# The first expert layer of a four-stage kernel on one core: tokens sorted by chunk of four experts, 11 pairs of tile and chunk in place of eight chunks over all tokens

## What was changed

For each batch, the tokens with their normalised form, the code of their expert and their place are scattered to DRAM in the order of their chunk (four indirect stores by GpSimd), and read back sorted. A sorted batch of four tiles and eight chunks has at most 11 pairs of tile and chunk that meet, and TensorE works on these 11 pairs, each of 128 tokens. Which tile and chunk a pair has is computed by VectorE and read into registers by TensorE, ScalarE and SyncE. SyncE loads the first weights of each pair from DRAM, as 11 loads. The place travels with the token to the end, so no order is restored. The result stays in token-major form, and the transposes back are gone. The diff, cut to its core:

```diff
+ROW0 = 2 * D + 2
+CODE, PLACE = 2 * D, 2 * D + 1
+PAIRS = NJ + NC0 - 1
...
+            def load_by_chunk(b):
+
+                sp.wait_ge(sem["pairs_ready"], b + 1)
+                if b:
+                    sp.wait_ge(sem["h_psum"], PAIRS * b)
+                for i in range(PAIRS):
+                    c = sp.value_load(pair_chunk[0:1, b, i:i + 1], min_val=0, max_val=NC0 - 1)
+                    sp.dma_start(w1_own[:, i:i + 1], w1_in[:, bass.ds(c, 1)]).then_inc(sem["w1_own_loaded"], 16)
+                    if i == PAIRS // 2:
+                        if b:
+                            sp.wait_ge(sem["xc_ready"], b)
+                        sp.wait_ge(sem["chunks_sorted"], 16 * NJ * (b + 1))
+                        sp.dma_start(xs0[:], by_chunk[b].rearrange("(t p) d -> p t d", p=P)).then_inc(
+                            sem["by_chunk_loaded"], 16)
+
+            for b in range(NB):
+                load_by_chunk(b)
...
+                if b is not None:
+
+                    pool.wait_ge(sem["pos0_ready"], b + 1)
+                    for j in range(NJ):
+                        nc.gpsimd.indirect_dma_start(
+                            out=by_chunk[b], out_offset=bass.IndirectOffsetOnAxis(ap=pos0[:, b, j:j + 1], axis=0),
+                            in_=row0[:, b % 2, j], in_offset=None).then_inc(sem["chunks_sorted"], 16)
...
-                def hidden(k):
-                    if B:
-                        evacuate(ht[:, k], bank[2 + k % 2][:], "h_psum", NC0 * b + k + 1, "h_ready",
-                                 ACT.Relu, bias=A1["b1"][:, k:k + 1])
+                def hidden(*pairs):
+                    if not B:
+                        return
+                    for i in pairs:
+                        c0 = act.value_load(pair_chunk[0:1, b, i:i + 1], min_val=0, max_val=NC0 - 1)
+                        evacuate(ht[:, i % 4], bank[2 + i % 2][:, 0:P], "h_psum", PAIRS * b + i + 1, "h_ready",
+                                 ACT.Relu, bias=A1["b1"][:, bass.ds(c0, 1)])
...
+                    nc.vector.tensor_copy(row0[:, a % 2, :, CODE], mc0[:])
+                    nc.vector.tensor_copy(row0[:, a % 2, :, PLACE], C["place"][:, a * NJ:(a + 1) * NJ])
+                    link(tt(upto0[:, :, 1:NC0], spread(mc0[:], 2, NC0 - 1),
+                            spread(C["desc0"].rearrange("p (c e) -> p c e", e=4)[:, 1:NC0, 0], 1, NJ), ALU.is_gt), "B")
+                    tt(oc0[:], upto0[:, :, 1:NC0 + 1], upto0[:, :, 0:NC0], ALU.subtract).then_inc(
+                        sem["chunks_known"], 1)
+
+                def places0():
+
+                    dve.wait_ge(sem["rank_psum0"], b + 1)
+                    link(tt(mine0[:], bank[2][:, RK0].rearrange("p (j c) -> p j c", j=NJ), oc0[:], ALU.mult), "B")
+                    with nc.allow_low_precision("whole numbers below 512"):
+                        reduce(pos0[:, b], mine0[:], ALU.add).then_inc(sem["pos0_ready"], 1)
+
+                def pairs0():
+
+                    tt(crossed[:], spread(C["steps"][:, 1:NJ], 2, NC0 - 1),
+                       spread(bank[2][:, CT0][:, 1:NC0], 1, NJ - 1), ALU.is_ge).then_inc(sem["ranks_read0"], 1)
+                    dve.wait_ge(sem["ranks_read0"], b + 1)
+                    link(reduce(event[:], crossed[:], ALU.add), "E")
+                    link(tt(happened[:], event_of[:], spread(event[:], 1, PAIRS), ALU.is_gt), "E")
+                    link(reduce(pair_tile_f[:], happened[:], ALU.add), "E")
+                    nc.vector.tensor_copy(pair_tile[:, b], pair_tile_f[:])
+                    tt(pair_chunk[:, b], C["slots"][:, 0:PAIRS], pair_tile_f[:], ALU.subtract).then_inc(
+                        sem["pairs_ready"], 1)
+
+                def experts0():
+
+                    dve.wait_ge(sem["by_chunk_loaded"], 16 * (b + 1))
+                    nc.vector.tensor_copy(place_s[:, b], xs0[:, :, PLACE])
+                    if b:
+                        dve.wait_ge(sem["oht_psum"], b)
                     for j in range(NJ):
-                        last = tt(oh0[:, j], spread(cd0[:, j], 1, 4), spread(spread(mc0[:, j:j + 1], 2, E0)[:, 0], 1, 4),
-                                  ALU.is_equal)
+                        last = nc.vector.tensor_scalar(oh0[:, j], desc4[:], xs0[:, j, CODE:CODE + 1], None, ALU.is_equal)
                     last.then_inc(sem["onehot_ready0"], 1)
...
-                def up0(k):
+                def ranks0():
+
+                    at = bank[2][:, RK0]
+                    pe.wait_ge(sem["chunks_known"], b + 1)
+                    mm(at, before[:], flat(oc0[:]), True, False)
+                    for j in range(NJ - 1):
+                        mm(at[:, (j + 1) * NC0:], ones[:], spread(oc0[:, j], 1, NJ - 1 - j), False, False)
+                    for j in range(NJ):
+                        mm(at, ones[:], spread(upto0[:, j, 0:NC0], 1, NJ), False, j == NJ - 1)
+                    for j in range(NJ):
+                        last = mm(bank[2][:, CT0], ones[:], upto0[:, j, 0:NC0], j == 0, j == NJ - 1)
+                    last.then_inc(sem["rank_psum0"], 1)
+
+                def sorted0():
+
+                    pe.wait_ge(sem["by_chunk_loaded"], 16 * (b + 1))
+                    for j in range(NJ):
+                        last = nc.tensor.transpose(bank[3][:, cols(j)], xs0[:, j, D:2 * D], ident)
+                    last.then_inc(sem["xts_psum"], 1)
+
+                def experts0():
+
+                    pe.wait_ge(sem["onehot_ready0"], b + 1)
+                    pe.wait_ge(sem["ranks_read0"], b + 1)
+                    oht_psum = bank[2][:, 0:SEQ // 2].bitcast(BF16)
+                    for j in range(NJ):
+                        last = nc.tensor.transpose(oht_psum[:, cols(j)], flat(oh0[:, j]), ident_b[:])
+                    last.then_inc(sem["oht_psum"], 1)
+
+                def bias0():
+
+                    if b:
+                        pe.wait_ge(sem["xc_ready"], b)
+                    pe.wait_ge(sem["oht_ready"], b + 1)
+                    for j in range(NJ):
+                        mm(bank[4][:, cols(j)], oht[:, cols(j)], b2_split[:], j == 0, False)
+                    pe.wait_ge(sem["xts_ready"], b + 1)
+                    pe.wait_ge(sem["w1_own_loaded"], 16 * PAIRS * (b + 1))
+
+                def up0(*pairs):
 
                     if not B:
                         return
-                    if k == 0:
-                        pe.wait_ge(sem["oht_ready"], b + 1)
-                    if k >= 2:
-                        pe.wait_ge(sem["h_ready"], NC0 * b + k - 1)
-                    mm(bank[2 + k % 2][:], w1[:, k], xt_b[:, b % 2], True, False)
-                    mm(bank[2 + k % 2][:], flat(notsel[:, k * 4:(k + 1) * 4]), oht[:, b % 2], False, True).then_inc(
-                        sem["h_psum"], 1)
-
-                def down0(k):
+                    for i in pairs:
+                        t = pe.value_load(pair_tile[0:1, b, i:i + 1], min_val=0, max_val=NJ - 1)
+                        c0 = pe.value_load(pair_chunk[0:1, b, i:i + 1], min_val=0, max_val=NC0 - 1)
+                        if i >= 2:
+                            pe.wait_ge(sem["h_ready"], PAIRS * b + i - 1)
+                        mm(bank[2 + i % 2][:, 0:P], w1_own[:, i], xt_s[:, bass.ds(t * P, P)], True, False)
+                        mm(bank[2 + i % 2][:, 0:P], flat(notsel[:, bass.ds(c0 * 4, 4)]), oht[:, bass.ds(t * P, P)], False, True
+                           ).then_inc(sem["h_psum"], 1)
+
+                def down0(*pairs):
+
                     if not B:
                         return
-                    if k == 0 and CC:
-                        pe.wait_ge(sem["xc_ready"], b)
-                    pe.wait_ge(sem["h_ready"], NC0 * b + k + 1)
-                    mm(bank[4][:], w2[:, k], ht[:, k], k == 0, False)
+                    for i in pairs:
+                        t = pe.value_load(pair_tile[0:1, b, i:i + 1], min_val=0, max_val=NJ - 1)
+                        c0 = pe.value_load(pair_chunk[0:1, b, i:i + 1], min_val=0, max_val=NC0 - 1)
+                        pe.wait_ge(sem["h_ready"], PAIRS * b + i + 1)
+                        last = mm(bank[4][:, bass.ds(t * P, P)], ht[:, i % 4], flat(w2[:, bass.ds(c0, 1)]), False,
+                                  i == PAIRS - 1)
+                        if i == PAIRS - 1:
+                            last.then_inc(sem["y_psum0"], 1)
...
-                up0(4)
-                down0(3)
                 probs_t1(0)
-                up0(5)
+                if B:
+                    sorted0()
                 if DD:
                     ranks1()
                 spare(10, 11)
                 probs_t1(1)
+                if B:
+                    experts0()
                 scores1(3)
                 spare(4)
                 values1(0)
-                down0(4)
+                if B:
+                    bias0()
+                up0(0, 1)
                 if A:
                     pe.wait_ge(sem["probs_ready0"], a + 1)
```

(91 more changed lines are left out.)

46 lines of the change are left out of this document (23 added, 23 removed).

## The computation

```python
x = x + L0_xattn(layernorm(x), ctx, mask)      # stage A
x = x + L0_ffn(layernorm(x))                   # stage B
x = x + L1_xattn(layernorm(x), ctx, ctx)       # stage C
x = x + L1_ffn(layernorm(x))                   # stage D, 8 experts of width 512

def L0_ffn(x):                                 # x: (2048, 128)
    routed_idx = argmax(x @ router_w.T + router_b)          # 32 experts
    def expert_mlp(w1, b1, w2, b2):                         # w1 128x32, w2 32x128
        h = relu(x @ w1 + b1)
        return relu(h @ w2 + b2)
    y_all = vmap(expert_mlp)(weights1, bias1, weights2, bias2)
    return y_all[routed_idx, arange(n)]
```

## Where the time went without the edit

| what | value |
| --- | --- |
| time, median of 3 runs | 283.96 us (283.28 to 284.28) |
| span of the profiled execution | 282.5 us |
| TensorE (PE) busy in it | 228.3 us, 81% |
| VectorE (DVE) busy | 162.6 us, 58% |
| ScalarE (ACT) busy | 111.5 us, 39% |
| GpSimd (POOL) busy | 91.5 us, 32% |
| chain that ended last | PE 64%, DVE 20%, ACT 5%, POOL 3%, DMA 2% |

### One profiled run, no edit

One profiled execution on the slowest core, in us unless ns is written; L12 is line 12 of the kernel. 1 busy time (PEld: TensorE's weight loads), 2 busy tenths in 40 slices (PEclk: granted clock), 3 DMA queues, 4 the chain that ended last, 5 costly groups with the idle time before them and its releaser, 6 DMA issues.

```text
span 282.5 us, 4329 instructions
## 1 busy us (share of the span) xinstructions
PE 228.3 (81%) x1264; PEld 161.0 (57%) x1264; DVE 162.6 (58%) x563; ACT 111.5 (39%) x210; POOL 91.5 (32%) x107
## 2 busy tenths in 40 slices
PE   0783279977999987899969998678999696999970
PEld 0362154434455762456744556455888595899960
DVE  3697740346745679377657365493866584255540
ACT  1101012332345433425423335335665354477730
POOL 4047200121301114301346025053362477145451
PEclk9998557999999999999997999999999979799996
DMA  6992000000000000000020007244010044223300
GB/s 210 414 424 114 0 0 2 0 0 0 0 2 0 2 0 2 0 0 0 2 76 0 0 19 206 71 115 112 26 62 25 5 139 131 74 79 95 81 14 0
DMA packets 9975, 17.68 MB, mean 63 GB/s; under 512 B 1857, under 2 KB 7621, under 8 KB 9698
## 3 DMA queue, kind: packets, MB, share of 16 engines
q1 hardware_dynamic: 7314, 8.18, 9.7%
q10 hardware_dynamic: 720, 5.55, 4.8%
q0 software_dynamic: 1920, 3.69, 4.1%
HBM read 12.01 MB, written 6.31 MB: 65 GB/s over the span
## 4 chain that ended last, share of the span: by engine, by line
PE 64%; DVE 20%; ACT 5%; issue 3%; POOL 3%; DMA 2%; SPq 0%; ACTq 0%; DVEq 0%; POOLq 0%
PE bank L893 56%; PE bank L903 6%; DMA pk<-pack 2%; POOL kblk L312 1%; DVE xn_c L633 1%; DVE sh L538 1%; DVE max L541 1%; DVE xn_d L633 1%; PE bank L949 1%; DVE st_B L622 1%; DVE st_A L622 1%; ACT pt L403 1%; DVE x_b L538 1%; POOL pn L368 1%; DVE xn_b L633 1%
## 5 line engine op out<-in xcount | busy, mean ns | idle before, releaser
L331 POOL DMA_INDIRECT out<-x_a x30 | 29.5, 982 | 40.4 <-DVE x_a L644 38.4
L893 PE MATMUL bank<-xt_b,w 128*128 128x512 f32 x64 | 36.4, 652 | 2.8 <-ACT oht L403 2.8
L893 PE MATMUL bank<-ht,w 128*128 128x512 f32 x64 | 33.2, 603 | 0.0
L403 ACT ACTIVATE ht<-bank,pk 128x512 f32<-128x512 f32 x32 | 21.9, 683 | 22.4 <-PE bank L893 22.3
L541 DVE TENSOR_REDUCE max<-bank 128x16 f32<-128x512 f32 x20 | 13.6, 681 | 21.9 <-PE bank L893 21.8
L381 POOL DMA_INDIRECT sorted_tokens<-row,pos x16 | 15.9, 991 | 16.9 <-DVE pos L658 12.4
L444 ACT ACTIVATE ex<-sh 128x512 f32<-128x512 f32 x16 | 10.1, 630 | 26.9 <-DVE sh L538 26.7
L893 PEld LDWEIGHTS bank<-vblk,pt 128*128 128x128 f32 x128 | 15.9, 193 | 3.5 <-ACT pt L403 2.0
L893 PEld LDWEIGHTS bank<-xt_b,w 128*128 128x128 f32 x64 | 11.6, 204 | 10.7 <-issue 7.9
L893 PE MATMUL bank<-vblk,pt 128*128 128x36 f32 x128 | 15.9, 270 | 1.6 <-ACT pt L403 1.6
L403 ACT ACTIVATE pt<-bank 128x512 f32<-128x512 f32 x20 | 11.8, 591 | 13.1 <-PE bank L903 13.1
(11 more groups left out here) (207 smaller groups left out, 510.7 us busy)
## 6 DMA issues: line engine op xcount, KB each, us to landing
slot_in<-sorted_tokens SPq DMA_DIRECT2D x30, 128.5 KB, 2.0
fc<-fc_in ACTq DMA_DIRECT2D x1, 2048.0 KB, 10.6
proj<-proj_in ACTq DMA_DIRECT2D x1, 2048.0 KB, 15.7
sorted_tokens<-empty_row SPq DMA_DIRECT2D x13, 128.5 KB
w<-w_in ACTq DMA_DIRECT2D x2, 512.0 KB, 5.7
x_a<-x_in SPq DMA_DIRECT2D x1, 768.0 KB, 7.8
cst<-consts SPq DMA_DIRECT2D x1, 695.0 KB, 6.7
pk<-pack SPq DMA_DIRECT2D x1, 577.0 KB, 5.4
```

Source lines behind the costliest of these rows:

```text
L331: nc.gpsimd.indirect_dma_start(out=out_rows, out_offset=bass.IndirectOffsetOnAxis(ap=down[:, r, D:].bitcast(U32), axis=0), in_=down[:, r, ...
L403: nc.scalar.activation(dst, src, func, **kw).then_inc(sem[ready], 1)
L893: return nc.tensor.matmul(dst, lhsT, rhs, start=start, stop=stop)
```

## On the chip

Change in run time: +34.7%.

The changed kernel takes 383.41 us (median of 4 runs, 382.55 to 383.69) against 284.12 us before: a ratio of 1.347, 95% interval 1.341 to 1.353. It is 99 us slower.

A forecast was written before the change was run, and what follows sets the result against it. It took TensorE as the bound before, and a chain ahead of the experts after: 18 + 13 + 9 = 40 us a step where it was 30 to 40, about 3 us more on average, giving 295 us, range 268 to 325 us.

The forecast's parts named there:

- sum for the length of a step: Steps 1 to 4: waiting, register loads and other products add to 40 us a step, where it was 30 to 40.
- 18 us until the pairs can start: Head of a step: ranks, scatters, sorted read and eleven weight loads have all landed at about 18 us.
- 13 us of register loads: TensorE, 11 pairs a batch: four loads a pair at an estimated 0.3 us, 1.2 us a pair, 13 us a batch.
- 9 us of other products: TensorE, beside the register loads: some 9 us of other products that the program puts in the same stretch.
- TensorE sets the end of the steps: Steps 1 to 4: smaller products give TensorE about 8 us a step, 32 us in all, if nothing else ends it.
- The 3 us by which 40 us was to exceed the steps before: Steps 1 to 4: about 3 us more a step on average, and more where loads take 0.4 us.
- The other side: Register loads hide behind running products, steps fall to 29 to 34 us, kernel ends at 270 us; chance of faster 0.34.
- GpSimd's scatters delay the query sum of stage A: Stage A, on GpSimd: the scatters delay the query sum by about 3 us.

## Review

### Why the prediction had the direction and missed the size

The main cause of the 99 us is the register loads on TensorE. The change reads each pair's tile and chunk from memory into registers, twice for each of 44 pairs, 176 loads. With half of these loads taken away the kernel took 345.5 us, with a fixed list in place of all of them 316.0 us, against 383.4 us: they cost 67.4 us. The second cause is where the pairs stand in the fixed order of the engines: late in a step, from stage C's first products with its values on. The old kernel with the small arithmetic (11 fixed pairs in place of 8 chunks over all tokens, nothing sorted) took 279.5 us in the old order and 303.7 us in the new one, 24.2 us more. By an estimate from the trace, about 7 us of that are its transposes back of the result, which the new order puts last and the changed kernel does not have. The whole account, each line the median of a kernel and the difference to the one above:

| kernel | us | difference |
| --- | --- | --- |
| before | 284.6 | |
| small arithmetic, fixed list, old order, nothing sorted | 279.5 | -5.1 |
| the same, pairs late in the order | 303.7 | +24.2 |
| with ranks, places and pairs computed, tokens taken token-major | 312.2 | +8.5 |
| with eleven weight loads a batch | 311.7 | -0.5 |
| with scatters to DRAM and sorted read | 316.0 | +4.3 |
| with two register loads a pair on TensorE | 345.5 | +29.6 |
| with four, the changed kernel | 383.4 | +37.9 |

The shares hold for this order of adding; another order could divide them otherwise. The -0.5 and +4.3 us are within the spread of the runs.

The step of the prediction that failed is its sum for the length of a step: 18 us until the pairs can start, 13 us of register loads and 9 us of other products, 40 us in all. It was 59.6 us on average, 24.6 us until the first pair and 35.0 us from there to the end. Two things were wrong in it. The price of a register load was less than half of what the trace shows. And the part without the loads, 27 us by the forecast, was 43 us when the loads on TensorE were taken away.

Point by point:

- *TensorE sets the end of the steps, and it is given about 8 us a step, 32 us in all, if nothing else ends the step.* The condition mattered more than the number. In the kernel before, VectorE waited for TensorE ahead of the write that ends a step for 0.9 us, in one step of four. Alone, the smaller arithmetic was worth 5.1 us. Two of the four steps kept their length (36.3 us after 36.4 us, 40.6 us after 40.1 us). In these steps TensorE's granted clock fell from 1.00 to 0.83 and 0.87 and its busy time by only 2.5 and 3.9 us, and part of the chain that ended last went over to the softmax on VectorE and ScalarE. Which of the two weighs more was not tried apart. The Trainium skill, "TensorE: Matmul & The Clock Gate", section "The HAM clock gate", says that the array's clock is 1.2 or 2.4 GHz depending on how busy the array has been. The traces agree: in the first step of stage B the clock was 0.91 with TensorE busy for 25.1 of 29.8 us, and 0.53 in the changed kernel with 31.5 of 54.8 us.
- *The sort chain lets the pairs start only 18 us into a step, and this is what ends it.* The chain was read well for the first step of stage B, which begins near 41 us in the changed kernel: the first product of a pair began at 59.9 us, 19 us in, and 12.6 us in without scatters, sorted read and weight loads. But in the three steps that also hold stage C the first pair began 24.4, 30.2 and 24.7 us in, and without scatters, sorted read and weight loads still 22.2, 29.9 and 23.9 us in. There it was held by the order in which ScalarE and TensorE work. The way through DRAM and the weight loads together cost 3.8 us.
- *A register load at an estimated 0.3 us, so 1.2 us a pair and 13 us a batch.* The load instruction is 0.30 us in the record, but the next load starts 0.7 us after it: four of them are 2.8 us, and a pair took 3.06 us where nothing else stood between. Eleven pairs are then 11 x 2.8 = 31 us a batch. The forecast had read an upper bound of 0.6 us from SyncE's loads and then used half of it. The kernel before has 30 register loads on TensorE of its own, in stage D, and its trace shows most of this price. In the window from 200 us on, the first load starts at 201.2 us and its arithmetic and check at 201.6 and 201.8 us:

```profile
L942 PEldq TENSOR_LOAD <-eid x27: 296/302/597, 201.2 to 271.8; - x27
L942 PEldq FUSED_REGOPS  x27: 151/151/156, 201.6 to 272.2; - x27
L942 PEldq SEQ_ASSERT  x27: 18/18/18, 201.8 to 272.4; - x27
```

  The Trainium skill, "Perfetto Trace Analysis", section "Sequencer-only Instruction (DRAIN, etc)", says that the profile shows only the execution of such an instruction and leaves out decoding and what follows it. By that rule the distance from start to start is what to read, and the trace agrees, with 0.30 + 0.15 + 0.02 us recorded in 0.7 us.
- *Beside the loads, 9 us of other products in the same stretch.* With a fixed list in place of all loads on TensorE, the stretch from the first pair to the end of a step was still 19.9 us on average. The sum has no term for the pairs' own products, 5.7 us a batch by the prediction's own count, nor for the clock, which was 0.59 and 0.77 in the first two of these steps. Which of these fills the stretch was not tried apart.
- *A step is 18 + 13 + 9 = 40 us.* It was 59.6 us on average ((279.3 - 41) / 4). With 31 us in place of 13 the same sum gives 58 us, but that it comes so near is luck: 24.6 us stood in place of 18 ahead of the first pair, and 35.0 in place of 31 + 9 behind it. In time, the loads cost 67.4 us, 16.9 us a step, not far from the 13 us forecast, since part of their 31 us takes the place of other waits. On that reckoning the larger part of the miss lies in the 18 + 9 = 27 us, which were 43 us with no load on TensorE. The 3 us by which 40 us was to exceed the steps before hold for the last three (37.3 us on average); against all four (35.4 us) it is 4.6 us, and the forecast from the same sum about 302 us.
- *The other side: register loads hide behind running products, and the kernel ends at 270 us.* A part of each load was hidden, since they cost 0.38 us each over all 176 and not 0.7 us. But even with none of them the kernel took 316.0 us, and with neither sort nor loads nor late order it took 279.5 us, so 270 us was out of reach for this change.
- *GpSimd's scatters delay the query sum of stage A by about 3 us.* This was near. The sum began 0.9, 2.4 and 2.7 us after its second input was ready in the first three steps of stage B, behind the scatters and, in the second and third, one more sum of GpSimd. What it cost is part of the 4.3 us of the whole way through DRAM.
- The prediction left TensorE's clock out of its sums. That the clock at half speed cost time of its own is not shown: with four more products under each pair's loads the mean clock rose from 0.706 to 0.80 and the time stayed at 382.7 us. Those products take array time of their own, and that kernel waits for the hidden values ahead of the loads, so a gain may be hidden there.

### What to carry to other kernels

Count a dynamic tile index on TensorE as sequencer time, here 0.7 us from load to load, and compare it with the product that it addresses: stage D of this kernel has one load for a tile of some 2 us of products, while four loads for a pair of 128-column products did not pay; a value used twice should be held in its register (37.9 us here). When an average of TensorE's busy time says that it is the bottleneck, look first at whether the operation that ends a step waits for it, here 0.9 us in all, and test the smaller arithmetic alone with fixed indices before building the machinery that makes it possible: here it was worth 5.1 us of 284. Short dependent products do better spread over the waits of the other stages: putting them together late in the step cost 24.2 us without adding any work, some 7 us of it because the transposes back then stand last.

### What the runs showed of the hardware that was not expected

- A register load from SBUF is 0.30 us in the record on TensorE's sequencer, with register arithmetic (0.15 us) and a range check (0.02 us) behind it, and the next load starts 0.7 us after it. On ScalarE and SyncE the load itself took 0.28 and 0.27 us (medians).
- SyncE issued the weight loads, with a register load each, at about 1.2 us from one to the next: in the first step of stage B, six within 6.14 us from the first start to the last end, at 0.33 us for one.
- The granted clock of TensorE fell to 0.50 in the stretch from 41.1 to 57.9 us of the changed kernel, where it was busy for 6.1 of 16.8 us. Over the whole kernel, the 128x512 f32 matmuls of stage A's queries were 1.1 us on average, where they were 0.8 us before.
